# Reordered normalisations and activations, a cross-partition maximum on TensorE, and a last step without GpSimd

**Profiler page.** The page is one execution under the profiler, slowest core; times in us unless marked ns, Lnnn a source line. Parts: engine busy times, 40 slices in busy tenths (PEclk is TensorE's granted clock), DMA queues, the critical chain, the costliest instruction groups (busy, mean ns, idle before and its releaser), DMA issues.

```text
span 2391.2 us, 38295 instructions
## 1 busy us (share of the span) xinstructions
PE 2349.6 (98%) x12276; PEld 2000.5 (84%) x12276; DVE 1387.7 (58%) x2476; ACT 1208.2 (51%) x1748; POOL 1678.2 (70%) x1321
## 2 busy tenths in 40 slices
PE   7999999999999999999999999999999999999997
PEld 6888888888888888878888888888888888888886
DVE  5556565555666666656555555555555555565655
ACT  6645545554444444435454555444444444466563
POOL 4767777777777777766777777777777776574675
PEclk9999999999999999999999999999999999999999
DMA  4343443344434444454444333443333333512212
GB/s 150 126 132 126 143 134 126 125 143 143 145 128 135 133 144 137 164 196 146 141 135 133 121 131 130 140 140 128 116 106 111 112 119 116 211 62 71 80 62 98
DMA packets 165954, 307.16 MB, mean 128 GB/s; under 512 B 22384, under 2 KB 102256, under 8 KB 163184
## 3 DMA queue, kind: packets, MB, share of 16 engines
q1 hardware_dynamic: 138992, 269.93, 34.0%
q10 hardware_dynamic: 26880, 36.18, 4.6%
HBM read 219.02 MB, written 87.03 MB: 128 GB/s over the span
## 4 chain that ended last, share of the span: by engine, by line
PE 75%; DMA 2%; issue 2%; DVE 2%; ACT 2%; POOL 1%; SPq 0%; DVEq 0%; ACTq 0%; POOLq 0%
PE proj L2017 45%; PE yp L2017 15%; PE sc L2064 4%; PE sc L2087 4%; PE sc L2090 3%; PE sc L2077 3%; DMA k_blocks<-pd 1%; DMA v_tok<-v_blocks 1%; DMA k_tok<-k_blocks 0%; DVE pd L1503 0%; ACT k L918 0%; ACT sq L932 0%; POOL w_odd L595 0%; ACT piece L1010 0%; DVE g L1548 0%
## 5 line engine op out<-in xcount | busy, mean ns | idle before, releaser
L2017 PE MATMUL proj<-xb,w_odd 128*128 128x512 f32 x2694 | 703.5, 399 | 6.4 <-DVE q L1474 3.3
L2017 PE MATMUL proj<-xb,w_even 128*128 128x512 f32 x2694 | 678.1, 395 | 6.8 <-DVE xb L1418 3.3
L2017 PEld LDWEIGHTS proj<-xb,w_even 128*128 128x128 f32 x2694 | 496.7, 189 | 108.9 <-issue 4.8
L2017 PEld LDWEIGHTS proj<-xb,w_odd 128*128 128x128 f32 x2694 | 488.2, 188 | 105.5 <-DVE q L1474 7.6
L610 POOL TENSOR_TENSOR qd<-q,table 128x512 f32<-128x512 f32 x128 | 164.0, 1294 | 194.6 <-ACT q L918 194.6
L1548 DVE TENSOR_TENSOR g<-sc,g 128x512 f32<-128x512 f32 x128 | 88.5, 691 | 301.4 <-ACT sq L932 301.4
L1555 DVE TENSOR_TENSOR y<-yp,y 128x512 f32<-128x512 f32 x240 | 164.4, 685 | 123.7 <-PE yp L2017 122.5
L601 POOL TENSOR_TENSOR ow_lo<-v_tok,ow_hi 128x1024 fp32r<-128x1024 f32 x32 | 76.7, 2397 | 226.2 <-ACT ow_hi L886 226.2
L2017 PE MATMUL proj<-x_t,f_hi 128*128 128x512 f32 x896 | 212.6, 389 | 0.0
L2017 PE MATMUL yp<-ow_hi,g_hi 128*128 128x512 f32 x512 | 202.3, 395 | 0.3 <-issue 0.3
L2017 PE MATMUL yp<-ow_hi,g_lo 128*128 128x512 f32 x512 | 199.5, 390 | 0.0
(11 more groups left out here) (193 smaller groups left out, 4415.9 us busy)
## 6 DMA issues: line engine op xcount, KB each, us to landing
raw<-w_attn SPq DMA_DIRECT2D x128, 512.0 KB, 3.7
k_blocks<-pd SPq DMA_DIRECT2D x64, 512.0 KB, 3.5
k_tok<-k_blocks SPq DMA_DIRECT2D x256, 128.0 KB, 2.8
v_blocks<-vf SPq DMA_DIRECT2D x64, 512.0 KB, 2.7
v_tok<-v_blocks SPq DMA_DIRECT2D x248, 128.0 KB, 2.8
v_tok<-w_out SPq DMA_DIRECT2D x32, 512.0 KB, 4.4
fraw<-w_ints SPq DMA_DIRECT2D x13, 1024.0 KB, 4.9
piece<-w_ints ACTq DMA_DIRECT2D x21, 512.0 KB, 4.2
```

Of the source, the lines that this page charges most:

```text
L2017: last = pe.matmul(psum, s, m, start=start and n == 0, stop=n == len(terms) - 1, skip_group_check=more)
```

**Timings so far.**

| what | value |
| --- | --- |
| time, median of 3 runs (range) | 2395.8 us (2392.81 to 2396.52) |
| the profiled execution's own time | 2393.14 us |
| its span | 2391.2 us |
| TensorE matmul busy (PE) | 2349.6 us, 98% |
| TensorE weight load (PEld) | 2000.5 us, 84% |
| GpSimd (POOL) | 1678.2 us, 70% |
| VectorE (DVE) | 1387.7 us, 58% |
| ScalarE (ACT) | 1208.2 us, 51% |
| granted TensorE clock, mean | 0.997 |

**Computes.**

```python
x = x + layernorm(attention(layernorm(x)))
x = x + layernorm(ffn(layernorm(x)))

def attention(x):                       # 32 heads of 128, blocks of 32 tokens
    q, k, v = silu(x @ qkv_w.T)         # per head
    for each block:                     # state kv is carried along the sequence
        intra = (q k^T * diag_decay) v
        inter = (q * q_decay) kv
        kv = kv * block_decay + (k * k_decay)^T v
        attn = intra + inter
    normed = norm_w * attn * rsqrt(mean(attn^2) + eps)
    return (sigmoid(x @ gate_w.T) * normed) @ out_w.T

def ffn(x):                             # 1792 hidden, ternary integer weights times scales
    return (silu(x @ gate_w.T) * (x @ up_w.T)) @ down_w.T
```

**Patch.**

- The sum over partitions for the integers' maximum: GpSimd's all-reduce is replaced by a TensorE transpose of the 128 partial maxima and a VectorE reduction of one row.
- The eps of the layernorm's variance goes into ScalarE's square root as a bias, and a square root of eps is taken early at the start and near the end.
- ScalarE normalises the piece ahead of the activation of K's second block; in the window with `begun` VectorE computes the piece's scales ahead of the output weights' scaling.
- VectorE's K and Q sums stand ahead of the weights' scaling and of a state update; ScalarE applies two of V's activations ahead of its copy for G; in the batch's change two transfers of activations are issued earlier.
- The last tiles: tiles 0 and 1 are scaled and added on VectorE in one operation and shifted on ScalarE; tiles 2 and 3 are normalised on ScalarE and added on VectorE; GpSimd's add is gone and one output transfer is issued by ScalarE.

```diff
                     activations(T_3, 7)
                     activations(B_21, 2)
                     activations(T_1, 5)
+                    activations(B_22, 3)
+                    activations(T_4, 4)
                 if next_weights:
                     weights(w + 1, VV, pair + 1 if not isinstance(pair, int) else (pair + 1) % PAIRS)
                 if second_batch:
                     out_weights(w, pair, v_turned=2)
-                    activations(B_22, 3)
-                    activations(T_4, 4)
                 if not next_weights:
                     v_read(w, 1, apart=True)
                     ffn_activations(0, 0, 1)
...
             for t in range(CH):
                 sp.wait_ge(final_done, 2 * CH + t + 1)
                 sp.dma_start(out_tiles[2, :, t], y[:, t]).then_inc(out_sent, 16)
-            for t in range(CH):
-                if t == 2:
-                    sp.wait_ge(final_done, 3 * CH + 1)
-                else:
-                    sp.wait_ge(last_done, min(t + 1, 3))
-                sp.dma_start(out_tiles[3, :, t], y[:, CH + t]).then_inc(out_sent, 16)
+            sp.wait_ge(last_added, 1)
+            sp.dma_start(out_tiles[3, :, 2], y[:, CH + 2]).then_inc(out_sent, 16)
+            sp.wait_ge(last_shifted, 1)
+            sp.dma_start(out_tiles[3, :, 0], y[:, CH]).then_inc(out_sent, 16)
+            sp.wait_ge(last_added, 2)
+            sp.dma_start(out_tiles[3, :, 3], y[:, CH + 3]).then_inc(out_sent, 16)
             sp.wait_ge(out_sent, 16 * (2 + 2 * CH))
 
         @block.gpsimd
...
             with pool.Fori(2 * CH + 1, PAIRS - 1) as w:
                 window(w)
             window(PAIRS - 1)
-            pool.wait_ge(part_done, 1)
-            pool.partition_all_reduce(all_max[:, :], part_max[:, :], P,
-                                      bass.bass_isa.ReduceOp.max).then_inc(all_max_done, 1)
             window(PAIRS)
             window(PAIRS + 1, first=True, rms_of=0, tile=0)
             with pool.Fori(PAIRS + 2, PAIRS + BT + 1) as w:
...
                                    ALU.mult).then_inc(y2_scaled, 1)
             hidden_lo(final, 1, 1)
             last_residual(2)
-            pool.wait_ge(normed, normed_count(norm_c[3], 0))
-            pool.tensor_tensor(y[:, CH + 2], y[:, CH + 2], y2_last[:, CH + 2], ALU.add).then_inc(final_done, 1)
 
         @block.scalar
         def _(act):
             def square_root(number):
+                z = number % 4
                 act.wait_ge(var_ready, number + 1)
-                act.activation(stdev[:, number % 4], var_eps[:, number % 4],
-                               ACT.Sqrt).then_inc(sd_ready, 1)
+                if number in norm_a:
+                    act.activation(stdev[:, z], var_eps[:, z], ACT.Sqrt).then_inc(sd_ready, 1)
+                else:
+                    act.activation(stdev[:, z], meanvar[:, z, :, 1], ACT.Sqrt,
+                                   bias=eps[:, :]).then_inc(sd_ready, 1)
 
             def normalise(src, dst, number, tiles=range(CH)):
                 act.wait_ge(scale_ready, number + 1)
...
                 keep_s1(w, QQ)
                 if part is not None:
                     piece_root(part)
-                split_out_hi(a)
+                if not begun:
+                    split_out_hi(a)
                 if finish is not None:
                     normalise_tile(finish)
                 split_hi_s(w, VV)
-                activate(w, KK, OUT22)
                 if part is not None:
                     normalise_piece(part)
+                if begun:
+                    split_out_hi(a)
+                activate(w, KK, OUT22)
                 square(a, 0, 0)
                 gated_hi(a, 0, 0)
                 split_hi_a(w, VV)
...
                 if into_ffn:
                     act.wait_ge(wlo_a_done, kinds_until(w, GG))
                     act.dma_start(fraw[:, :, :, :, :], w_ffn[0]).then_inc(fraw_in, 16)
+                activate(w, VV, OUT22)
+                activate(w, VV, OUT12)
                 keep_s1(w, GG)
-                activate(w, VV, OUT22)
+                activate(w, VV, OUT21)
                 if next_weights:
                     split_hi_s(w + 1, KK)
-                activate(w, VV, OUT12)
-                if next_weights:
                     split_hi_a(w + 1, KK)
-                activate(w, VV, OUT21)
                 if part is not None:
                     store_low(part)
                 if into_ffn:
...
                 act.activation((k, q)[kind][:, h, half(s)], proj[n % 4][:, :], ACT.Silu).then_inc(silu_done, 1)
 
             def first_window():
+                act.wait_ge(eps_done, 1)
+                act.activation(root_of_eps[:, :], eps[:, :], ACT.Sqrt)
                 square_root(0)
                 normalise(y_tile(0), y_tile(0), 0)
                 split_hi_plain(KK)
...
             final = FSTEPS - 1
             down_convert(final // 2)
             down_split_hi(final // 2, final - 1)
-            for t in range(2):
-                ffn_silu(final, t)
-                hidden_hi(final, 1, t)
+            ffn_silu(final, 0)
+            hidden_hi(final, 1, 0)
+            ffn_silu(final, 1)
+            act.activation(root_of_eps[:, :], eps[:, :], ACT.Sqrt)
+            hidden_hi(final, 1, 1)
             square_root(norm_c[2])
             final_norm(2)
             square_root(norm_c[3])
             final_norm(3, (2, 3))
+            for t in range(2):
+                act.wait_ge(last_scaled, t + 1)
+                act.activation(y[:, CH + t], y[:, CH + t], ACT.Identity,
+                               bias=shift[:, norm_c[3] % 4, t:t + 1]).then_inc(last_shifted, 1)
+            act.wait_ge(last_shifted, 2)
+            act.dma_start(out_tiles[3, :, 1], y[:, CH + 1]).then_inc(out_sent, 16)
 
         @block.vector
         def _(dve):
...
                 z = number % 4
                 dve.wait_ge(ln_own, own[0])
                 for t in range(CH):
-                    dve.bn_aggr(meanvar[:, z, t], stats[:, z, t]).then_inc(ln_own, 1)
-                own[0] += CH
-                dve.wait_ge(ln_own, own[0])
-                if extra is None:
-                    dve.tensor_scalar(var_eps[:, z], meanvar[:, z, :, 1], LN_EPS, None,
-                                      ALU.add).then_inc(var_ready, 1)
-                else:
+                    aggregated = dve.bn_aggr(meanvar[:, z, t], stats[:, z, t])
+                    if extra is None and t == CH - 1:
+                        aggregated.then_inc(var_ready, 1)
+                    else:
+                        aggregated.then_inc(ln_own, 1)
+                        own[0] += 1
+                if extra is not None:
+                    dve.wait_ge(ln_own, own[0])
                     dve.tensor_tensor(var_eps[:, z], meanvar[:, z, :, 1], extra,
                                       ALU.add).then_inc(var_ready, 1)
 
...
                                   LN_EPS / (HEADS * HD), LN_EPS * RMS_EPS,
                                   ALU.mult, ALU.add).then_inc(rms_ready, 1)
 
+            def all_maximum(psum):
+
+                dve.wait_ge(part_turned, 1)
+                dve.tensor_reduce(all_max[0:1, :], psum[0:1, chunk(1)], AX.X, ALU.max).then_inc(all_max_done, 1)
+
             def first_statistics(tiles):
 
                 for t in tiles:
...
                     rms(rms_of, yp[0])
                     first_statistics((6, 7))
                     first_variances()
+                    all_maximum(yp[0])
                 if not begun:
                     keep_s2(w, KK)
                     update_state(a, 0, 0)
...
                 if finish is not None:
                     scales_of(finish)
                 keep_s3(w, KK)
-                if not begun:
+                finish_22(w, KK)
+                if begun:
+                    update_state(a, 0, 1)
+                    finish_12(w, KK)
+                    scales_of_piece(part)
                     scale_out_weights(a)
-                finish_22(w, KK)
-                finish_12(w, KK)
-                if begun:
+                else:
                     scale_out_weights(a)
-                if part is not None:
-                    scales_of_piece(part)
+                    finish_12(w, KK)
+                    if part is not None:
+                        scales_of_piece(part)
                 gate(a, 0, 0)
                 finish_21(w, KK)
                 keep_s2(w, QQ)
...
                 turn_k(w, 1, 1)
                 if checks is not None:
                     look_at_block(checks, 0)
+                keep_s3(w, QQ)
                 update_state(a, 1, 0)
-                keep_s3(w, QQ)
+                finish_22(w, QQ)
                 turn_k(w, 0, 0)
-                finish_22(w, QQ)
                 turn_k(w, 0, 1)
                 update_state(a, 1, 1)
                 finish_12(w, QQ)
...
 
             def first_window():
                 dve.memset(ints_max[:, :], 0.0).then_inc(max_done, 1)
```

(42 more changed lines are left out.)

**After the run.** Run time went down by 0.7%.

The changed kernel took 2376.6 us (median of 4 runs, 2375.45 to 2377.06) against 2394.7 us (4 runs, 2392.81 to 2396.52): a ratio of 0.993 with a 95% interval of 0.9918 to 0.9943, so 18.1 us faster. The profiled execution took 2375.45 us.

The account below looks back on a forecast made before the run. The prediction took TensorE, busy for 98% of the span, to bound the kernel. It summed 4.7 + 3.5 + 2.0 + 0.2 = 10.4 us off 2395.8 us, about 2385.4 us, with 2380 to 2391 us at 8 in 10.

Parts of the forecast that it names:

- an edit gains only where TensorE stands idle: Whole kernel: TensorE is busy for 98% of the span, so gains come only in its idle time or after its last matmul.
- The piece, 3.0 us: TensorE waits seven times, 3.7 us in all, for ScalarE's normalised piece; normalising it an activation earlier gains 3.0 us.
- The other short waits, 0.5 us: TensorE's other short waits, in the same place as those for the piece: 0.5 us gained.
- the other windows, nothing: Reordering in all the other windows buys nothing, since TensorE hardly waits there.
- The 0.6 us that it feared in each of 31 windows: Risk: V's earlier activations and VectorE's later state update make TensorE wait, 18.6 us in all, about 2404 us; slower 0.05.
- The all-reduce, 4.7 us: Cross-partition maximum: a TensorE transpose and short VectorE reduction replace GpSimd's all-reduce, taking back 4.7 of 5.3 us.
- The end, 2.0 us: After the last matmul: eps in the square root's bias and merged tile operations make last sum and output transfer 2.0 us earlier.
- The start, 0.2 us: At the start: the variance's add of eps costs 0.2 us, which is gained.

**Why the prediction was wrong.**

It forecast 10.4 us off, to 2385.4 us (2380 to 2391 us); 18.1 us were measured, to 2376.6 us. The direction was right. The step that failed is the pricing of windows 1 to 10: 3.0 us for the wait for the piece and 0.5 us for the other short waits there, with the sentences that an edit gains only where TensorE stands idle, taken from the record, and that reordering buys nothing in the other windows. These windows gave 13.2 us of the profiled span's 17.6 us, 5.2 us of them in time in which TensorE was recorded as busy.

**The main cause.** In windows 1 to 8 TensorE, in its fixed order, depended on several chains of nearly equal length: the normalised piece of the second batch's tokens, VectorE's Q sums, and V's way from ScalarE through DRAM back to VectorE, whose transposes stand ahead of the next window's K sums. The change shortens all of them. With the Q sums moved alone the kernel took 2391.0 us, with the piece moved alone 2392.3 us and with V's activations moved alone 2394.2 us, gains of 2.7, 1.4 and -0.5 us over before, the last two not clear of none; with all three together it took 2382.8 us, 11.5 us off. Each alone sent the wait to the next chain: in windows 3 to 8, after the Q sums' move, TensorE waited 5.7 us for K's sums (1.0 us before), and after the piece's move 5.0 us for the Q sums (1.5 us before). With V's order put back in the changed kernel it took 2384.8 us, 8.2 us more than with it. V's chain shows on VectorE, in its wait for V's transfer in windows 3 to 8: 3.9 us before, 11.3 us with the Q sums moved alone, 16.8 us with V's order put back, and none with all three edits or in the changed kernel.

**The piece, 3.0 us.** The prediction took the 3.7 us of recorded waiting as the most there was to gain. Moved alone, the piece gave 1.4 us, 2.1 us by the traces in windows 1 and 2 and nothing in windows 3 to 8, where the Q sums took over the wait. And idle time was no measure of what a wait costs: in window 3 the recorded 0.28 us moved the matmuls behind by 0.45 us, and two further stretches, with 0.15 and 0.18 us between the records, cost 0.5 us each. The Trainium skill says, in "Perfetto Trace Analysis", section "Tensor Engine Instruction (MATMUL, LD_WEIGHTS)", that the end of a matmul in a trace is an estimate from the instruction's size and not observed. The trace is in line with it: in a stream, matmuls of 128 columns start 0.11 us apart and are recorded with 0.27 us each, those of 512 columns 0.23 us apart and with 0.39 us, so that the beginning of a wait lies under the record of the matmul ahead. The Trainium skill's "TensorE: Matmul & The Clock Gate", section "Single matmul latency", gives a single bf16 matmul at full clock a constant of 166 ns beside its columns. The trace has something of that size for float32 matmuls, which does not show the cause: 0.45 us less 0.28 us are 0.17 us for the piece, 0.40 us less 0.15 us are 0.25 us for Q's third sum, at a granted clock of 1.00.

**The other short waits, 0.5 us, and the other windows, nothing.** The trace had more in windows 1 to 10 than the prediction used: 10.2 us of idle time in all. And windows 9 and 10, which hold no piece, gave 2.5 us; with V's activations moved alone they gave 2.7 us. The prediction saw V's new order only as a risk. The 0.6 us that it feared in each of 31 windows did not come: windows 11 to 15 and 18 to 30 are the same to 0.02 us.

**The all-reduce, 4.7 us.** By the windows' lengths before and after it gave 2.4 us; put back alone in the changed kernel it cost 3.3 us by the medians and 5.1 us by the traces. The mechanism was right and the size is uncertain. GpSimd stands idle 11 us in the changed kernel too, for a transfer of weights that the change itself made late: behind two transfers of activations it lands 9.9 us into window 16, against 4.4 us before. So GpSimd goes on 10.0 us into the window, against 13.5 us before and 17.3 us with the all-reduce put back; without the later transfer it might go on sooner, which was not run. Window 16 takes 69.8 to 72.2 us in the six traces with the all-reduce, of which that of the kernel before is the shortest, and 66.8 and 67.2 us in the two without it. A gain made earlier was lost there: V's move alone brought window 16 forward by 2.1 us, and window 17 started no sooner than before.

**The end, 2.0 us.** The last part is 2.9 us shorter, and from the last matmul's start to the end of the span it is 2.8 us (13.36 to 10.60 us). The mechanism was right: the eps went into the square root, and the last work on a tile is done 2.5 us sooner. The last part takes 409.9 to 410.2 us in the five traces with the old end and 407.3 to 407.7 us in the three with the new one.

**The start, 0.2 us.** The start is 0.9 us longer in the trace, but traces of kernels with the same start differ by 1.7 us, so this gain is not shown.

**What stays open.** Windows 3 to 8 take 385.1 us in the one trace with the three edits alone, 382.2 us in the changed kernel and 381.8 us in it with the all-reduce, which comes later, put back. One of K's sums ahead of the scaling of the output weights may explain this: at the scaling VectorE waits for the transfer of the norm's weights, 3.1 us in these windows with the three edits, 0.6 and 0.2 us in the other two. But the waits that TensorE had left there were for K's first two sums, which stand ahead of the scaling in every kernel, and the edit was not run by itself. Nor were the two earlier transfers of activations: with them and the all-reduce window 16 takes 71.9 us, within the 69.8 to 72.2 us of the five traces without them.

**What to carry to other kernels.**

Where an engine in a fixed order waits for several helpers in every round, the recorded wait is that of the last chain only: price the whole round against the shortest round of the same work, not the sum of idle times. Here windows 1 to 8 took 64.45 to 67.04 us before, and windows 11 to 15, where TensorE lacks only the piece's transposes, 62.67 us; the changed kernel's shortest window with a piece took 63.07 us. Test such edits together and by leaving one out, since an edit that brings nothing alone can be worth much beside the others. And a gain made early can be given back at the next place where another engine or a transfer sets the time, so read it again at the end.

**What was not expected of the hardware.**

A wait of TensorE with 0.28 us of idle time recorded cost 0.45 us, and one of 0.40 us showed 0.15 us; over windows 1 to 10 each gap that went was worth on average 0.25 us more than its record. GpSimd's all-reduce is recorded with 0.38 us but stands between idle stretches of 6.4 and 7.7 us before and 10.8 and 7.1 us when it was put back, none of which names another engine or a transfer as its end. Its input was ready 0.6 us ahead of window 16, and GpSimd's next work began 13.5 us into the window before, 9.1 us after the transfer for that work had landed.
